# Ternary weights: own buffers for the quantized pieces, weight sums formed on GpSimd, and a reordered change of layers

## Chip, cores and metric

One Trainium2 chip, 8 cores. Every core runs the same program on one of the 8 sequences (4096 tokens of 1024 features), and they exchange nothing. The metric is the device time of the slowest core in microseconds (us).

## What is computed

```python
def attn(x):                       # per sequence
    u = rmsnorm(x) ; Bu = u @ B_w.T            # 1024 -> 256 states
    h_t = lam * h_{t-1} + Bu_t                 # scan over time
    x = x + h @ C_w.T + D_skip * u
    z = rmsnorm(x)
    return x + (silu(z @ w1.T) * (z @ w3.T)) @ w2.T        # 1024 -> 2736 -> 1024

def ffn(x):
    bit = lambda x, w, b: act_quant(rmsnorm(x)) @ weight_quant(w).T + b
    return bit(gelu(bit(x, w1, b1)), w2, b2)               # 1024 -> 4096 -> 1024

x = x + attn(layernorm(x))
x = x + ffn(layernorm(x))
```

`weight_quant` rounds a weight divided by the mean of all |w| to -1, 0 or 1 (ternary). `act_quant` rounds a row to 8 bits by its own largest value.

## The kernel before

**First layer.** The 4096 tokens go through in 16 tiles of 256 tokens (t = 0 to 15, the loops over `t`), each in two halves b = 0, 1. For a tile TensorE (PE) runs 22 slices fs = 0 to 21 of the gated network (`gate_val`, L985, the last slice L978). ScalarE (ACT) applies SiLU (`silu`, L770), VectorE (DVE) multiplies (`gate_val`, L1249). Three PSUM buffers stand between them: slice fs + 3 starts when the product of slice fs is done. Then PE does the way down (`down`, L997, 4 runs of 22 matmuls). Between the slices stand the pieces of the next tile: statistics, scan, the transposes (L1006). After `down` DVE adds (`add_out`, L1257) and takes the statistics of the result (`stats_out`, L1266); GpSimd (POOL) turns them into a scale (`stats_e`, L514 to L519), ACT centres (`centre`, L778), DVE finds the peak and quantizes to integers (`peak`, L1276; `quant`, L1282 to L1305). SyncE (SP) stores the quantized half tile to DRAM (`store_xq`, L358), four rearranging transfers each.

**The weights of the second layer** are quantized on the side, in 128 pieces of 128 x 512: pieces 0 to 63 are the first matrix (f1), pieces 64 to 127 the second (f2), in groups of four (a quad). In tiles 2 to 5 ACT sums |w| (`abs_pieces`, L791). From tile 6 on pieces are made ternary, 13 a tile from tile 7 on: six between the slices (table `TERN`, L267), then three and four around `add_out(t, 0)` at the end of the tile; the last tile has 13 between its slices (L268). A piece goes: POOL loads it (`load_2`, L544) into one of four buffers TQ; DVE scales and rounds it (`step`, L1312), clamps it (L1315); ACT takes the rounding constant off and writes fp8 (`tern_out`, L813); POOL stores it (`store_b`, L549). For f2 DVE also forms four differences a quad (L1324, L1330, L1332, L1338; T1 to T4), since the second product runs as seven block products of a Strassen-Winograd scheme. The fp8 result lies in the TQ buffer itself, so `load_2` of piece i + 3 waits until the store of piece i - 1 has landed:

```python
                q.wait_ge(d_ts[i % NTQ], 16 * (i // NTQ))        # load_2, L543
```

**Second layer.** The tokens go in 32 blocks of 128 (i), two to a pair p. PE runs `up(i)` (L1121): 8 groups g of 8 matmuls over the ternary f1q. DVE scales (`pre`, L1477, which needs the block's scale SC of `scale_in` on POOL, L659), ACT applies GELU and squares (L906, L913), DVE takes the peak (L1486), POOL makes scales (`chain`, L665 to L681), DVE quantizes H (`quant_h`, L1500 to L1305). SP rearranges H into AB by 16 transfers a block (`load_ab`, L426). DVE forms the sums SS (`sums`, L1522), PE runs seven products (`product`, L1149) in the order DN_ORDER, DVE adds each to the output (`take`, L1537), SP stores it (L432).

**The change of layers.** In tile 15 SP loads blocks 0 to 2 of x (`load_xa`, L367), the bias, and f1q (L406, 32 transfers). After the last ternary store PE runs `up(0)`, `up(1)`, the way down of tile 15, then `up(2)`, `up(3)` and the products of pair 0. SP then has, in this order: 32 transfers of `load_ab` (after tile 15's way down), the stores of x, block 3 of x, the quantized tile 15, the residual XO (L415). POOL has `load_f2` (L692), tile 15's `stats_e` and `scale_e`, then `skip_b` (L687), which waits for XO, and among them `scale_in(2)` and `scale_in(3)`. Each engine works its own list in order; a wait holds up all that is behind it.

## Time and profile before

| | |
|---|---|
| median of 3 runs | 2148.26 us (2132.7 to 2220.72) |
| the profiled execution | 2135.91 us |
| its span on the slowest core | 2134.3 us (the cores: 2116.3 to 2134.3) |
| busy over the span | PE 1906.4, DVE 1381.0, ACT 795.9, POOL 606.7 us |
| granted TensorE clock, mean | 0.954 to 0.959 of full speed |

The durations in the prediction are those of the profiled execution. A mean over the span hides that the kernel has stages with different limits, so the time is read tile by tile: the last slice of each tile (L978) is a mark that PE passes once a tile, and the distance of two marks is the period of a tile.

### The profile page before, as it was taken

The numbers are of one execution on the slowest core, as the hardware profiler recorded it, in microseconds if no ns is written. First come the engines' busy times: TensorE is split into PE (matmuls) and PEld (weight loads), VectorE is DVE, ScalarE is ACT, GpSimd is POOL, SyncE is SP. The second block draws the span as 40 slices with busy tenths as digits, with TensorE's granted clock in tenths as the row PEclk, the third lists the DMA queues.
The fourth block names the chain that finished last, engine by engine and source line by source line (L and its number), as shares of the span: only waits on it lengthen the run. The fifth ranks groups of instructions, "written<-read, shape, count | busy, mean of one in ns | idle before, by whom it ended". The sixth has DMA issues, their size and how long they took to land.

```text
span 2134.3 us, 36652 instructions; the slowest of 8 cores (2116.3 to 2134.3 us)
## 1 busy us (share of the span) xinstructions
PE 1906.4 (89%) x11650; PEld 1131.5 (53%) x11650; DVE 1381.0 (65%) x2093; ACT 795.9 (37%) x1702; POOL 606.7 (28%) x1024
## 2 busy tenths in 40 slices
...
GB/s 193 167 81 104 139 159 184 189 128 75 100 95 81 92 99 98 68 118 112 80 106 101 202 107 165 89 89 90 89 89 89 90 89 89 89 90 90 89 80 79
DMA packets 407744, 232.87 MB, mean 109 GB/s; under 512 B 350592, under 2 KB 355712, under 8 KB 406144
## 3 DMA queue, kind: packets, MB, share of 16 engines
...
## 4 chain that ended last, share of the span: by engine, by line
PE 58%; DMA 15%; issue 8%; POOL 6%; DVE 6%; SPq 3%; ACT 3%; DVEq 0%; POOLq 0%; ACTq 0%
PE psO L1149 17%; PE psG L1121 15%; PE psG L985 12%; PE psO L997 5%; PE psBU L1121 5%; DMA f1h<-TQ 5%; DMA f2h<-TQ 4%; SPq L426 3%; DMA w<-w13T 2%; POOL TQ L544 1%; DMA xqh<-R 1%; PE psO L954 1%; PE psBU L936 1%; DVE SM L1178 1%; DMA TQ<-f1T 1%
## 5 line engine op out<-in xcount | busy, mean ns | idle before, releaser
L985 PE MATMUL psG<-ZT,w 128*128 128x256 bf16 x5376 | 651.8, 284 | 118.8 <-DVE GV L1249 106.8
L985 PEld LDWEIGHTS psG<-ZT,w 128*128 128x128 bf16 x5376 | 540.9, 102 | 221.6 <-issue 134.3
L1121 PE MATMUL psG<-f1q,XA 128*128 128x512 fp8e4 x1536 | 347.8, 383 | 30.5 <-DVE PRE L1477 18.9
L906 ACT ACTIVATE H<-PRE 128x512 f16<-128x512 f32 x256 | 160.2, 626 | 428.3 <-DVE PRE L1477 424.0
L1249 DVE TENSOR_TENSOR GV<-GS,psG 128x256 bf16<-128x256 bf16 x336 | 139.5, 416 | 233.8 <-ACT GS L770 225.3
L997 PE MATMUL psO<-w2sb,GV 128*128 128x512 bf16 x1256 | 285.4, 380 | 0.0
L1121 PEld LDWEIGHTS psG<-f1q,XA 128*128 128x128 f16 x1536 | 151.2, 99 | 217.0 <-issue 40.5
L770 ACT ACTIVATE GS<-psG 128x256 bf16<-128x256 f32 x352 | 131.0, 380 | 331.3 <-PE psG L985 326.1
L1149 PE MATMUL psO<-f2q,AB 128*128 128x512 fp8e4 x1024 | 231.1, 379 | 2.3 <-DVE XO L1537 1.1
L997 PEld LDWEIGHTS psO<-w2sb,GV 128*128 128x128 bf16 x1256 | 119.7, 98 | 160.2 <-issue 32.0
L1477 DVE SCALAR_TENSOR_TENSOR PRE<-psG,SC,B1T 128x512 f32<-128x512 f32 x192 | 143.0, 749 | 70.6 <-PE psG L1121 52.8
L1486 DVE TENSOR_REDUCE MX<-H 128x1 f32<-128x512 f16 x256 | 173.8, 679 | 19.3 <-ACT H L906 18.8
L1149 PE MATMUL psO<-f2q,SS 128*128 128x512 fp8e4 x768 | 174.3, 383 | 10.2 <-DVE SS L1522 8.8
L913 ACT ACTIVATE SQJ<-H 128x512 bf16<-128x512 f16 x256 | 161.7, 632 | 40.0 <-ACT H L906 7.5
L665 POOL TENSOR_SCALAR R<-MR 128x1 f32<-128x1 f32 x32 | 17.8, 556 | 542.2 <-DVE MR L1495 542.1
L1149 PEld LDWEIGHTS psO<-f2q,AB 128*128 128x128 f16 x1024 | 99.2, 98 | 126.5 <-issue 9.5
L813 ACT ACTIVATE TQ<-TQ,SM 128x512 fp8e4<-128x512 f32 x112 | 80.7, 721 | 216.3 <-DVE TQ L1315 85.8
L1537 DVE SCALAR_TENSOR_TENSOR XO<-psO,IV,XO 128x512 f32<-128x512 f32 x112 | 81.4, 737 | 83.2 <-PE psO L1149 83.2
L1149 PEld LDWEIGHTS psO<-f2q,SS 128*128 128x128 f16 x768 | 74.7, 99 | 104.8 <-issue 19.6
L1312 DVE TENSOR_SCALAR TQ<-TQ,SM 128x512 f32<-128x512 f32 x128 | 61.9, 483 | 101.7 <-DMA TQ<-f2T 59.3
L1121 PE MATMUL psBU<-f1q,XA 128*128 128x512 fp8e4 x512 | 120.9, 379 | 0.6 <-DVE PRE L1477 0.6
L791 ACT ACTIVATE TQ<-TQ 128x512 f32<-128x512 f32 x128 | 79.8, 626 | 36.7 <-DMA TQ<-f1T 23.3
...
## 6 DMA issues: line engine op xcount, KB each, us to landing
AB<-H SPq DMA_DIRECT2D x512, 64.0 KB, 2.3
...
```

Source lines behind the costliest of these rows:

```text
L770: e.activation(out=GS[n % 3][0:fsz, :], in_=psG[n % 3][0:fsz, 0:TT], func=AF.Silu).then_inc(a_si, 1)
L813: e.activation(out=TB[x], in_=TQ[x][:], func=AF.Identity, bias=NEGM, scale=1.0, saturate=False).then_inc(a_tb, 1)
L906: e.activation(out=H[i % 2][:, g * 512:(g + 1) * 512], in_=PRE[n % 4][:], func=AF.Gelu).then_inc(a_h, 1)
L913: e.activation(out=SQJ[:], in_=H[i % 2][:, g * 512:(g + 1) * 512], func=AF.Square, accum_out=MS8[:, g:g + 1]).then_inc(a_hsq, 1)
L985: mm = e.matmul(psG[n % 3][0:fsz, k * TT:(k + 1) * TT], w13[:, at:at + fsz], ZT[:, c, :], start=(c == 0), stop=(c == NC - 1))
L997: mm = e.matmul(psO[b][:, h * 512:(h + 1) * 512], gvs(t, fs)[:, b * 128:(b + 1) * 128], w2sb[0:fsz, fs, h * 512:(h + 1) * 512], start=(fs ...
L1121: mm = e.matmul(PS6[n % 4][:], xa(i, ch), f1q[:, g, ch, :], start=(ch == 0), stop=(ch == NC - 1))
L1149: mm = e.matmul(psD[BANK[P]], stationary(p, P, ch), f2q[n][:, ch, :], start=(ch == 0 and P in (A11, S1, A12)), stop=(ch == 15), skip_group ...
L1249: e.tensor_tensor(out=gvs(t, fs), in0=GS[n % 3][0:fsz, :], in1=val, op=ALU.mult).then_inc(v_gv, 1)
L1477: e.scalar_tensor_tensor(out=PRE[n % 4][:], in0=PS6[n % 4][:], scalar=SC[i % 2][:], in1=B1T[:, g * 512:(g + 1) * 512], op0=ALU.mult, op1=A ...
L1486: e.tensor_reduce(out=MX8[:, g:g + 1], in_=H[i % 2][:, g * 512:(g + 1) * 512], axis=AX.X, op=ALU.max, apply_absolute_value=True).then_inc( ...
L1537: e.scalar_tensor_tensor(out=x, in0=psD[BANK[P]], scalar=IV[i % 4][:], in1=x, op0=ALU.mult, op1=ALU.add).then_inc(v_dn, 1)
```

## The change

- **Ternary pieces.** DVE's `step` no longer works in place. It compares the loaded piece with half the mean (into TM, fp8), then with minus half the mean, and subtracts, which gives the ternary piece in fp8 in one of four ring buffers RB (the quarters of TQ[3]). ACT's `tern_out` is gone. Three TQ buffers are left for loads; `load_2` of piece i + 3 waits only until DVE has read piece i.
- **Weight sums.** The four differences of a quad are formed by POOL (`sum_2`) from the ternary fp8 pieces, T1 in the fifth RB, T2 and T4 in the sixth, T3 in RB[1].
- **Schedule.** 14 pieces a tile from tile 7 to 14 (seven between the slices, then three and four), and the last 5 in tile 15 at slices 2, 4, 6, 8, 9.
- **Quantized x.** `store_xq` writes rows to a DRAM tensor xrh in one transfer; `turn_xq`, one tile later, rearranges them from DRAM to DRAM in four.
- **Between the layers.** AB[0] lies lower in the memory, so `load_ab(0)` waits for H alone. SP's list is reordered, block 3 of x comes right behind it. ACT issues `load_ab` of the odd blocks after the block's last activation, in the whole second layer. Four SC buffers, so that `scale_in(0)` to `scale_in(3)` come first on POOL. Centre, peak and quantization of tile 15 move into block 2 of the second layer.
- **Last pair.** The products run in the order DN_LAST.

```diff
-DN_ORDER = (0, 4, 5, 1, 6, 2, 3)
-DN_AT = {P: n for n, P in enumerate(DN_ORDER)}
-NTQ = 4
+DN_USUAL = (A11, S1, S2, A12, S3, S4, A22)
+F2Q = {P: n for n, P in enumerate(DN_USUAL)}
+DN_LAST = (A11, A12, S1, S2, S4, S3, A22)
+NTA = 4
+NTQ = 3
...
+    xrh = dram("xrh", [T, D], FP16, "Internal").ap()
...
-    TQ = [sbA(s1, "TQ%d" % i, [128, 512], F32) for i in range(NTQ)]
-    TO = [sbA(s1, "TO%d" % i, [128, 512], FP8) for i in range(3)]
+    TQ = [sbA(s1, "TQ%d" % i, [128, 512], F32) for i in range(NTA)]
+    TO = [sbA(s1, "TO%d" % i, [128, 512], FP8) for i in range(2)]
+    TM = sbA(s1, "TM", [128, 512], FP8)
...
+    RB = [TQ[3][:, 128 * j:128 * (j + 1)].bitcast(FP8) for j in range(4)] + [w[:] for w in TO]
+    RB_OF = {T1: 4, T2: 5, T3: 1, T4: 5}
...
-    f2q = [sbA(s2, "f2q%d" % n, [128, 16, 512], FP8) for n in range(7)]
-    AB = [[sbA(s2, "AB%d%d" % (n, b), [128, 2, 8, 128, 2], FP16) for b in range(2)] for n in range(2)]
+    f2q = [sbA(s2, "f2q%d" % n, [128, 16, 512], FP8) for n in range(2)]
+    AB = [[sbA(s2, "AB0%d" % b, [128, 2, 8, 128, 2], FP16) for b in range(2)]]
+    f2q += [sbA(s2, "f2q%d" % n, [128, 16, 512], FP8) for n in range(2, 7)]
+    AB += [[sbA(s2, "AB1%d" % b, [128, 2, 8, 128, 2], FP16) for b in range(2)]]
...
-    SC = [sbA(s2, "SC%d" % i, [128, 1], F32) for i in range(2)]
+    SC = [sbA(s2, "SC%d" % i, [128, 1], F32) for i in range(4)]
...
-    P2 = {t: range(11 + 13 * (t - 7), 11 + 13 * (t - 6)) for t in range(7, 16)}
+    P2 = {t: range(11 + 14 * (t - 7), min(NPC, 11 + 14 * (t - 6))) for t in range(7, 16)}
...
-    TERN = {t: (2, 6, 9, 14, 15, 17) for t in range(NT)}
-    TERN[NT - 1] = (2, 4, 6, 8, 9, 10, 11, 12, 13, 14, 15, 16, 17)
+    TERN = {t: (2, 6, 9, 14, 15, 17, 18) for t in range(NT)}
+    TERN[P2_FIRST] = (9, 14, 15, 17)
+    TERN[NT - 1] = (2, 4, 6, 8, 9)
...
+    def load_ab(e, q, i):
+        p, b = divmod(i, 2)
+        q.wait_ge(v_hs, i + 1)
+        if p >= 2:
+            q.wait_ge(p_dn, 7 * (p - 1))
+        dst = AB[p % 2][b][:].rearrange("p h c t e -> p (h c) (t e)")
+        src = H[b][:].rearrange("p (k c n) -> p k c n", k=4, n=64)
+        for a in range(4):
+            for k in range(4):
+                e.dma_start(out=dst[32 * k:32 * (k + 1), :, 64 * a:64 * (a + 1)],
+                            in_=src[32 * a:32 * (a + 1), k]).then_inc(d_ab[p % 2][b], 16)
...
+            e.dma_start(out=rows(xrh, 2 * t + b), in_=R[b][:].bitcast(FP16)).then_inc(d_xq[b], 16)
+
+        def turn_xq(t, b):
+            q.wait_ge(d_xq[b], 16 * (t + 1))
             for a in range(4):
-                            in_=R[b][32 * a:32 * (a + 1)].bitcast(FP16).rearrange(
-                                "p (c n) -> p c n", n=64)).then_inc(d_xq[b], 16)
+                            in_=src.rearrange("w (c n) -> w c n", n=64)).then_inc(d_xr[b], 16)
 
...
+            if t > 1:
+                for b in range(2):
+                    turn_xq(t - 2, b)
...
-        q.wait_ge(p_o, NB)
-        for i in range(2):
-            load_ab(i)
+        load_ab(e, q, 0)
+        load_xa(3)
         for b in range(2):
             store_xo(NT - 1, b)
-        load_xa(3)
+        for b in range(2):
+            turn_xq(NT - 2, b)
         for b in range(2):
             store_xq(NT - 1, b)
         for b in range(2):
             q.wait_ge(d_xo[2 + b], 16 * (NT // 2))
         for b in range(2):
-            q.wait_ge(d_xq[b], 64 * NT)
+            turn_xq(NT - 1, b)
         for i in range(2):
             load_xo(i)
         for p in range(1, NB // 2 + 1):
...
-                load_ab(i)
-                load_ab(i + 1)
+                load_ab(e, q, i)
...
-                q.wait_ge(d_ts[i % NTQ], 16 * (i // NTQ))
+                q.wait_ge(v_tn, i - NTQ + 1)
...
-            q.wait_ge(a_tb, PB[i] + 1)
-            e.dma_start(out=weight_part(i), in_=TB[i % NTQ]).then_inc(d_ts[i % NTQ], 16)
+            e.dma_start(out=weight_part(i), in_=RB[i % 4]).then_inc(d_ts[i % 4], 16)
+
+        def sum_2(quad, W, a, b):
+            if quad or W in (T3, T4):
+                q.wait_ge(g_tt, SUM_AT(quad, W))
+            n = RB_OF[W]
+            if W == T1:
+                q.wait_ge(d_ts[4], 16 * quad)
+            if W in (T2, T4):
+                q.wait_ge(d_ts[5], 16 * (2 * quad + (W == T4)))
+            if W == T2:
+                q.wait_ge(g_tt, SUM_AT(quad, T1) + 1)
+            e.tensor_tensor(out=RB[n], in0=RB[a], in1=RB[b], op=ALU.subtract,
+                            saturate=False).then_inc(g_tt, 1)
+            q.wait_ge(g_tt, SUM_AT(quad, W) + 1)
+            e.dma_start(out=sum_part(quad, W), in_=RB[n]).then_inc(d_ts[n], 16)
 
         def step_2(i):
...
+            q.wait_ge(v_tn, i + 1)
+            if i + NTQ < NPC:
+                load_2(i + NTQ)
+            if i < NF1P:
+                store_b(i)
+                return
+            quad, n = divmod(i - NF1P, 4)
+            if n != 1:
+                store_b(i)
+            if n == 1:
+                sum_2(quad, T1, 1, 0)
             elif n == 2:
+                sum_2(quad, T2, 2, 4)
+                sum_2(quad, T3, 2, 1)
+            elif n == 3:
+                sum_2(quad, T4, 3, 5)
...
-                if fs in TERN_STORE[t]:
+                if fs in TERN[t]:
...
+        for i in range(6):
+            q.wait_ge(d_ts[i], STORED[i])
+        for i in range(4):
             scale_in(i)
...
+        stats_e(NT - 1, 0)
         q.wait_ge(p_o, NB)
+        stats_e(NT - 1, 1)
+        load_f2(2)
+        scale_e(NT - 1, 0)
+        load_f2(3)
+        scale_e(NT - 1, 1)
         for n in range(4, 7):
             load_f2(n)
...
-                if fs in TERN_OUT[t]:
-                    tern_out(t, 1)
...
+            if i % 2:
+                load_ab(e, q, i)
...
-            e.tensor_scalar(out=w[:], in0=w[:], scalar1=INV[:, wi:wi + 1], scalar2=MAGIC,
-                            op0=ALU.mult, op1=ALU.add).then_inc(v_tm, 1)
-            q.wait_ge(v_tm, 2 * i + 1)
-            e.tensor_scalar(out=w[:], in0=w[:], scalar1=MAGIC + 1.0, scalar2=MAGIC - 1.0,
-                            op0=ALU.min, op1=ALU.max).then_inc(v_tm, 1)
-            if i < NF1P or i % 4 == 0:
-                return
-            quad = (i - NF1P) // 4
...
+            e.tensor_scalar(out=TM[:], in0=w[:], scalar1=TH[:, 0, wi:wi + 1], scalar2=None,
+                            op0=ALU.is_gt, saturate=False).then_inc(v_tm, 1)
+            q.wait_ge(v_tm, i + 1)
+            if i >= 4:
+                q.wait_ge(d_ts[j], 16 * (i // 4))
+            if i >= NF1P + 4:
+                q.wait_ge(g_tt, SUM_AT(quad_of(i) - 1, (T1, T3, T3, T4)[j]) + 1)
+            e.scalar_tensor_tensor(out=RB[j], in0=w[:], scalar=TH[:, 1, wi:wi + 1], in1=TM[:],
+                                   op0=ALU.is_lt, op1=ALU.subtract, reverse1=True,
+                                   saturate=False).then_inc(v_tn, 1)
...
+                if i == 2 and g in (1, 3):
+                    peak(NT - 1, g // 2)
+                if i == 2 and g in (4, 6):
+                    quant(NT - 1, g // 2 - 2)
...
+            for P in dn_order(p - 1):
                 take(p - 1, P)
```

What stands in the lists of two engines there. POOL, from the two statistics ahead of the end of an f2 tile (L505 before, L520 after) to the first scale of the next: L544/L559 load a piece, L549/L563 store one, L554, L558/L578 store a difference, L575 forms one; L514/L529 begin `stats_e`. Before:

```order
L505 TENSOR_TENSOR SM<-SM,NEGH 128x1
L544 DMA TQ<-f2T 128x512
L549 DMA f2h<-TQ 128x512
L554 DMA f2h<-TO 128x512
L544 DMA TQ<-f2T 128x512
L554 DMA f2h<-TO 128x512
L558 DMA f2h<-TQ 128x512
L549 DMA f2h<-TQ 128x512
L514 TENSOR_SCALAR SM<-SM 128x1
```

After:

```order
L520 TENSOR_TENSOR SM<-SM,NEGH 128x1
L559 DMA TQ<-f2T 128x512
L563 DMA f2h<-TQ 128x512
L575 TENSOR_TENSOR TO<-TQ,TO 128x512
L578 DMA f2h<-TO 128x512
L575 TENSOR_TENSOR TQ<-TQ 128x512
L578 DMA f2h<-TQ 128x512
L559 DMA TQ<-f2T 128x512
L563 DMA f2h<-TQ 128x512
L575 TENSOR_TENSOR TO<-TQ,TO 128x512
L578 DMA f2h<-TO 128x512
```

The differences stand in POOL's list ahead of the statistics, each between the loads.

SP between the layers, from f1q on: L426/L359 is `load_ab`, L367/L395 a block of x, L358 the quantized x, L381 its rows and L387 their rearrangement. Before:

```order
L406 DMA f1q<-f1h 32x4x1024 x32
L438 DMA B2T<-b 128x1024
L426 DMA AB<-H 32x16x64 x32
L353 DMA xoh<-X 128x1024 x2
L367 DMA XA<-xqh 32x1024 x4
L358 DMA xqh<-R 512x1x64 x8
L415 DMA XO<-xoh 128x1024 x2
```

After:

```order
L437 DMA f1q<-f1h 32x4x1024 x32
L454 DMA B2T<-b 128x1024
L359 DMA AB<-H 32x16x64 x16
L395 DMA XA<-xqh 32x1024 x4
L377 DMA xoh<-X 128x1024 x2
L387 DMA xqh<-xrh 512x64 x8
L381 DMA xrh<-R 128x1024 x2
L387 DMA xqh<-xrh 512x64 x8
L446 DMA XO<-xoh 128x1024 x2
```

Block 3 of x has 16 transfers ahead of it instead of 34, and the residual XO has eight rearrangements more ahead of it. The other 16 of `load_ab` stand in ACT's list, behind the last activation of an odd block.

## Rows read from the trace of the kernel before

**Rows 1.** Windows: length, busy PE, PEld, DVE, ACT, POOL; clock, DMA, GB/s.
```profile
1416.00:2036.00 620.00, 618.89 (x2859) 278.10 (x2858) 489.58 (x634) 253.71 (x576) 167.69 (x192) 1.00 0.43 91
```
**Rows 2.** Timeline (start, us): last slice of tiles 5, 6, 11, 14, 15.
```profile
447.28 1.04 PE L978 MATMUL psG<-ZT,w 128*112 128x256 bf16 x8
...
512.93 1.04 PE L978 MATMUL psG<-ZT,w 128*112 128x256 bf16 x8
...
893.84 1.04 PE L978 MATMUL psG<-ZT,w 128*112 128x256 bf16 x8
...
1121.41 1.04 PE L978 MATMUL psG<-ZT,w 128*112 128x256 bf16 x8
...
1224.59 1.05 PE L978 MATMUL psG<-ZT,w 128*112 128x256 bf16 x8 [0.81 <-DVE GV L1249]
```
**Rows 3.** Timeline, the end of tile 7 and the start of tile 8.
```profile
606.41 0.49 DVE L1312 TENSOR_SCALAR TQ<-TQ,SM 128x512 f32<-128x512 f32 x1 [3.03 <-DMA TQ<-f1T]
...
607.06 0.54 POOL L544 DMA_DIRECT2D TQ<-f1T  x1 [2.69 <-DMA f1h<-TQ]
...
609.74 5.41 PE L985 MATMUL psG<-ZT,w 128*128 128x256 bf16 x48
...
617.86 6.89 PE L985 MATMUL psG<-ZT,w 128*128 128x256 bf16 x48 [2.71 <-DVE GV L1249]
...
628.46 1.15 ACT L778 ACTIVATE T<-X,SM 128x1024 f32<-128x1024 f32 x1 [10.79 <-POOL SM L519]
...
630.62 5.58 PE L985 MATMUL psG<-ZT,w 128*128 128x256 bf16 x32 [5.87 <-DVE GV L1249]
```
**Rows 4.** By source line: instructions, their ns (least/median/most).
```profile
L1324 DVE TENSOR_TENSOR TO<-TQ x16: 691/692/693, 872.5 to 1217.5; 128x512 fp8e4<-128x512 f32 x16
L687 POOL TENSOR_TENSOR XO<-XO,B2T x32: 2332/2353/2366, 1323.8 to 2081.4; 128x1024 f32<-128x1024 f32 x32
```
**Rows 5.** By source line and timeline: POOL and DVE at once, second layer.
```profile
L670 POOL TENSOR_SCALAR MR<-MR,R x32: 301/302/1363, 1244.9 to 2075.5; 128x1 f32<-128x1 f32 x32
...
1398.38 1.28 DVE L1500 TENSOR_SCALAR H<-H,G 128x4096 f16<-128x4096 f16 x1
...
1402.39 4.66 POOL L687 TENSOR_TENSOR XO<-XO,B2T 128x1024 f32<-128x1024 f32 x2
...
1406.64 1.50 DVE L1500 TENSOR_SCALAR H<-H,G 128x4096 f16<-128x4096 f16 x1
```
**Rows 6.** Waits of DVE in tile 15: total, times, longest.
```profile
DVE TQ L1312 <- DMA TQ<-f2T: 38.3, 9, 10.0
```
**Rows 7.** Timeline and DMA issues: f1q in tile 15.
```profile
1181.42 22.10 SPq L406 DMA_DIRECT2D f1q<-f1h  x32
...
f1q<-f1h SPq DMA_DIRECT2D x32, 128.0 KB, 9.0
```
**Rows 8.** Timeline and chain that ended last, between the layers.
```profile
1274.56 34.53 SPq L426 DMA_DIRECT2D AB<-H  x32
...
1296.03 5.66 PE L1121 MATMUL psG<-f1q,XA 128*128 128x512 fp8e4 x16 [14.59 <-DVE PRE L1477]
...
1316.67 7.31 PE L1121 MATMUL psG<-f1q,XA 128*128 128x512 fp8e4 x24 [10.35 <-DMA XA<-xqh]
...
1346.66 13.97 PE psO L1149 x64
```
**Rows 9.** Timeline of one pair in the second layer.
```profile
1403.54 21.15 SPq L426 DMA_DIRECT2D AB<-H  x32
...
1409.58 2.31 DVE L1305 STREAM_TRANSPOSE H<-H 128x2048 f32<-128x2048 f32 x1
...
1419.19 0.63 ACT L906 ACTIVATE H<-PRE 128x512 f16<-128x512 f32 x1 [24.26 <-DVE PRE L1477]
```
**Rows 10.** Timeline, the last pair.
```profile
2105.37 1.23 DVE L1522 TENSOR_TENSOR SS<-AB 128x2048 f16<-128x2048 f16 x1 [11.28 <-DMA AB<-H]
...
2106.75 9.93 PE L1149 MATMUL psO<-f2q,SS 128*128 128x512 fp8e4 x32 [8.78 <-DVE SS L1522]
```

More of the change, by code:

```diff
@@ L214, in build @@
     d_xq = [sem("d_xq%d" % b) for b in range(2)]
-    d_tq = [sem("d_tq%d" % i) for i in range(NTQ)]
+    d_xr = [sem("d_xr%d" % b) for b in range(2)]
+    d_tq = [sem("d_tq%d" % i) for i in range(NTA)]
     d_tw = [sem("d_tw%d" % i) for i in range(NTQ)]
-    d_ts = [sem("d_ts%d" % i) for i in range(NTQ)]
-    d_to = [sem("d_to%d" % i) for i in range(3)]
+    d_ts = [sem("d_ts%d" % i) for i in range(6)]
     a_set = sem("a_set")
@@ L234, in build @@
     v_tn = sem("v_tn")
[L235 to L236 removed]
+    g_tt = sem("g_tt")
     v_qr = sem("v_qr")
@@ L292, in chunks, with dn_order, dn_at, quad_of @@
         return ap.rearrange("p (c t) -> p c t", c=NC)
-    TB = [w[:, 0:128].bitcast(FP8) for w in TQ]
-    PB = {i: i if i < NF1P else NF1P + 3 * ((i - NF1P) // 4) + (0, None, 1, 2)[i % 4]
-          for i in range(NPC) if i < NF1P or i % 4 != 1}
-    def SUM_AT(i, W):
-        return 4 * ((i - NF1P) // 4) + (T1, T2, T3, T4).index(W)
+    def dn_order(p):
+        return DN_LAST if p == NB // 2 - 1 else DN_USUAL
+    def dn_at(p, P):
+        return 7 * p + dn_order(p).index(P)
+    F1_STORED = [16 * (NF1P // 4)] * 4 + [0, 0]
+    STORED = [16 * (NPC // 4)] * 4 + [16 * (NPC - NF1P) // 4, 32 * (NPC - NF1P) // 4]
+    def quad_of(i):
+        return (i - NF1P) // 4
+    def SUM_AT(quad, W):
+        return 4 * quad + (T1, T2, T3, T4).index(W)
     def piece(ap, i):
@@ L311, in weight_part, with sum_part @@
         return f2h[(B11, None, B22, B21)[n], quad]
-    def sum_part(i, W):
-        return f2h[W, (i - NF1P) // 4]
+    def sum_part(quad, W):
+        return f2h[W, quad]
     def xa(i, ch):
@@ L401, in sync_prog @@
                     q.wait_ge(p_val, NG * t + (5 if g == 0 else 9 if g < 5 else 13))
-                    for i in range(NTQ):
-                        q.wait_ge(d_ts[i], 16 * (NF1P // 4))
+                    for i in range(4):
+                        q.wait_ge(d_ts[i], F1_STORED[i])
                     part = f1h[g].rearrange("a r t -> (a r) t")
@@ L696, in pool_prog @@
         q.wait_ge(p_val, NG * NT)
-        for i in range(3):
-            q.wait_ge(d_to[i], 16 * ((NPC - NF1P) // 4))
-        for i in range(NTQ):
-            q.wait_ge(d_ts[i], 16 * (NPC // 4))
-        for i in range(2):
+        for i in range(6):
+            q.wait_ge(d_ts[i], STORED[i])
+        for i in range(4):
             scale_in(i)
-        for n in range(4):
+        for n in range(2):
             load_f2(n)
@@ L781, in load_abs @@
         def load_abs(i):
-            e.dma_start(out=TQ[i % NTQ][:], in_=piece(FT[PIECES[i][0]], i)).then_inc(
-                d_tq[i % NTQ], 16)
+            e.dma_start(out=TQ[i % NTA][:], in_=piece(FT[PIECES[i][0]], i)).then_inc(
+                d_tq[i % NTA], 16)
         def abs_pieces(t, n):
```

201 lines of the change are left out of this document (51 added, 150 removed).

## The prediction

> **What bounds the kernel now.** I read the waits of PE tile by tile first, then the timeline where they lie, then the lists of the engines that PE waits for. Most of the second layer is bound by PE alone: 618.89 of 620.00 us busy at full clock, 2859 matmuls at 0.217 us [rows 1]. Nothing in the change can win there, something can be lost. The first layer is different. The last slice of tile 6 starts 65.65 us after that of tile 5: that is a tile whose end has no ternary pieces. The five periods from tile 6 to tile 11, whose ends have f1 pieces, take 380.9 us, 76.2 each. The three from 11 to 14, with f2 pieces, take 227.6, 75.9 each. The last takes 103.2 [rows 2]. So the pieces cost about 10 us a tile, and 37 in the last.
>
> Why they do shows at a tile's end [rows 3]. A slice takes 1.80 us (5.41 for three). POOL may load piece i + 3 only when the store of piece i - 1 has landed (it waited 2.69 us for one), so the seven pieces at the end go at one in some 3.8 us; DVE, in order, waits 3.03 us for such a load with the output addition of the half tile behind it; and POOL reaches the scale of the second half (`stats_e`) so late that ACT's centring waits 10.79 us with the next SiLU behind it. PE then waits 2.71 and 5.87 us for the products. In tile 15, where SP's f1q crowds the same loads, DVE waits 38.3 us for pieces [rows 6].
>
> The second hole lies between the layers: from the end of tile 15's way down (1274.5, where SP may start `load_ab`) to the first product (1346.66) are 72.1 us, for 16 groups of `up`. PE waits 14.59 us for the scale SC(2), which stands on POOL behind f2q and tile 15's statistics, then 10.35 for block 3 of x, which stands on SP behind 34.53 us of `load_ab` [rows 8], and again for SC(3).
>
> **Sum, against the profiled execution of 2135.9 us** (span 2134.3; the median of the runs shown is 2148.3, 0.6% above, and I forecast a run like the profiled one).
>
> *Five f1 periods: 380.9 to 332.5, -48.* POOL's step is now a load and a store, 2 x 0.54 us [rows 3], with no landing to wait for; the seven take about 8 us instead of 27, less than the way down that covers them. The buffers now free when DVE has read them. The price is on DVE. The comparison isn't in the trace: 0.49 as the scaling [rows 3] or, written as fp8, up to 0.69 as the difference [rows 4]; I take 0.5. The subtraction has two inputs and fp8 out, 0.69 [rows 4]. With 0.2 for two waits on itself a piece is 1.4 us, was 1.1 with waits; 14 pieces are 20 us against 14. DVE is busy two thirds of the span, and PE has three buffers, 5.4 us, between. With three buffers the last of four pieces after `add_out(t, 0)` still waits 1 us or so for its load. I take 66.5; bounds 65.65 and 76.2. ACT loses 13 passes a tile, which nothing waited for in the middle of a tile.
>
> *Three f2 periods: 227.6 to 222, -6.* A GpSimd difference of 128x512 isn't in the trace. The addition of 128x1024 takes 2.35 us [rows 4], half is 1.18; fp8 could make it cheaper, down to half that, or dearer, so 0.6 to 2.4, and I take 1.2. A quad on POOL is 11 issues of 0.54 and four differences, with waits 11 us, and just four steps stand between the two statistics at a tile's end: `stats_e(t, 1)` comes some 8 us later than with f1 pieces, ACT's centring holds SiLU, PE stalls 4 to 6 us and loses clock. Besides, POOL and DVE hinder each other: a POOL instruction of 0.30 us takes 1.36 under a DVE one, and DVE's pass of 1.28 took 1.50 where it met the end of POOL's addition [rows 5]. Here 14 differences a tile, 17 us, meet a DVE that is busy two thirds of the span already and has 20 us of pieces a tile. I take 74; bounds 66.5 (all hidden) and 65.65 + 17 = 83 (all in the way).
>
> The Trainium skill (SBUF - State Buffer, section "SBUF: two separate sides") says that the pair of ports which VectorE and GpSimd share is an exclusive lock: whichever instruction starts first has it for its whole length, against VectorE instructions in a two-port mode or with two SBUF inputs. Rows 5 agree in both directions. By a rule of pure lock the three periods would be near the upper bound, 249 instead of 222; by one of free overlap 200.
>
> *Tile 15: 103.2 to 68, -35.* Five pieces, loaded before f1q begins, instead of 13. It begins with an f2 end (as 74), but has no work for a next tile (transposes, states), which I put at 4 to 6 us, an estimate. Bounds 62 and 74.
>
> *f1q, +8.* Before, its 32 issues ran from 1181.4 for 22.1 us and landed 9 later [rows 7], 31 us, under the stalls of tile 15. That cover is gone. It still follows the quantization of tile 14 at slice 7, with 10 issues for it and 12 for blocks 0 to 2 of x ahead, at 0.69 us each (22.1 / 32) 15 us. The last group is there 46 us after slice 7; PE wants it after 14 slices and 7 groups, 25 + 12 = 37. 9, less what the issues are shorter: 8; bounds 0 and 15.
>
> *Between the layers: 72.1 to 29.5, -43.* SC(0) to SC(3) are made first, block 3 of x comes behind 16 transfers that run under the way down, `load_ab(1)` goes through ACT in the same time. What is late next: XO, needed by the first `take`, behind the two rearrangements: 22 issues at 0.69 make 15 us, and some 10 for tile 15's quantization, so it is issued 25 us into this stretch and needed at 31. 16 x 8 x 0.217 = 27.8, and I add 1.7. Bounds 27.8 and 45.
>
> *ACT issues `load_ab`, 0.* SP's 32 issues take 21.15 us, 0.66 each. DVE is through with the second H at 1409.58 + 2.31 = 1411.9; 16 issues on ACT then end at 1422.5, 3.3 us behind 1419.19, where ACT's next GELU was, after an idle of 24.26 [rows 9]. Behind it on DVE stands the third `pre`. PE runs on over four PSUM buffers and would wait only for a GELU about 2 us later still. So nothing; bounds 0 and 15 pairs x 3.3 = 50.
>
> *Last pair, -7.* PE waits 8.78 us for the sums and runs slow after it (9.93 for 32 matmuls instead of 6.9) [rows 10], 11.8 together. DVE's two quantizations lie 8.3 us apart (1398.38 and 1406.64 [rows 5]), so that ACT's half ends 2.3 us before SP's second half did; and a second product, 3.5 us, fits in the gap. Bounds 3 and 11.8.
>
> Sum: -48 -6 -35 +8 -43 -7 = -131, 2005 us. The rows of quantized x free R by one transfer instead of four; I count nothing for it, nor for the second write and read of 8 MB.
>
> **Rivals.**
> *All hidden* (0.13). Differences short or beside DVE, f1q in time: f2 periods 66.5 (-22), tile 15 at 62 (-6), f1q 0 (-8): 1969. For it: PE's buffers. Against: rows 5.
> *The port* (0.17), POOL's differences and DVE's passes keep each other out nearly always [rows 5]. f2 periods 82, tile 15 at 74, f1 pieces with an fp8 comparison of 0.69 at 68.5: 24 + 6 + 10 = 40 more, 2045.
> *ACT's queue* (0.09). An issue costs more than 0.78 us there, (1424.4 - 1411.9) / 16; at 0.9 a pair loses 2 us or more and with the wake of the stall 4, 60 in all: 2065. For it: the same transfers took 34.53 / 32 = 1.08 us in the crowded stretch [rows 8]. Against: 0.66 in the steady state [rows 9].
> *The change doesn't free the loads* (0.04). POOL itself comes late, since each step waits for DVE's, and with three buffers the end of a tile goes on as before: f1 and f2 periods as they were, 54 more, 2059.
> *Slower than before* (0.02). ACT's issues again, from 12.5 + 131 / 15 = 21.2 us for 16, 1.33 us an issue: each pair then stalls PE by 8.7 us or more, which eats all of the gain. At 1.51 it is 2% slower, 2179.
> *Forecast* (0.55), its own range 1985 to 2025.
>
> **How the numbers follow.** 1965 to 2052 holds the forecast, the first two rivals and part of the third. A measurement of this kernel tells about 2% from no change, 43 us. Faster by more, under 2093: all but the slower rival and the tails of ACT's queue, 0.94. Within: 0.04. Slower: 0.02.
>
> **What would show it.** In the profile after: the marks of the last slices 66 to 67 us apart in f1 tiles and 72 to 76 in f2 tiles, no wait of POOL for a store and none over 1.5 us of DVE for a load; GpSimd differences of about 1.2 us, longer where they meet DVE; tile 15 at 68; PE waiting for f1q some us in `up(0)`; 16 groups without a hole; ACT's 16 issues in 10.6 us and PE still 99.8% busy in the second layer. Wrong it is if PE waits once in each pair, if DVE's slices fall behind in f1 tiles too, or if f1q keeps PE for over 15 us.

## The result, and the profile after the change

The changed kernel takes 2129.26 us (median of 18 runs, 2121.8 to 2276.28) beside 2135.15 us of the kernel before (18 runs): ratio 0.9961, interval 0.9948 to 0.9974. Some executions run several per cent longer, with a lower granted clock on one or both halves of the chip: times are medians of all executions (for E13, of which half ran so, the two others are given), ratios and intervals are of the others alone. By the 2% that the prediction takes for a clear difference the time hasn't changed; the interval puts the gain at 0.4%, and not at 6%. The forecast of 2005 us and its range from 1965 to 2052 are missed.

The profiled execution has a span of 2120.2 us, 14.1 less than before. The same marks, last slice of tiles 5, 6, 11, 14 and 15 in the timeline (beside [rows 2]):

```profile
441.18 1.04 PE L971 MATMUL psG<-ZT,w 128*112 128x256 bf16 x8
...
505.39 1.04 PE L971 MATMUL psG<-ZT,w 128*112 128x256 bf16 x8
...
826.17 1.04 PE L971 MATMUL psG<-ZT,w 128*112 128x256 bf16 x8
...
1049.86 1.04 PE L971 MATMUL psG<-ZT,w 128*112 128x256 bf16 x8
...
1121.96 1.04 PE L971 MATMUL psG<-ZT,w 128*112 128x256 bf16 x8
```

At the last of these marks the changed kernel is 102.6 us ahead. By stages, with what was forecast:

| stage | before | after | change | forecast |
|---|---|---|---|---|
| start to tile 6's mark | 512.9 | 505.4 | -7.5 | 0 |
| five f1 periods | 380.9 | 320.8 | -60.1 | -48 |
| three f2 periods | 227.6 | 223.7 | -3.9 | -6 |
| tile 15 | 103.2 | 72.1 | -31.1 | -35 |
| last slice to the way down | 30.0 | 50.0 | +20.0 | +8 |
| way down to pair 1's first product | 137.3 | 122.7 | -14.6 | -43 |
| 13 pairs | 677.1 | 762.2 | +85.1 | 0 |
| end | 65.4 | 63.3 | -2.1 | -7 |

So the first layer gave somewhat more than forecast, and the second layer, where nothing was counted, took most of the gain back. Windows, in the columns of [rows 1], of an f1 tile, an f2 tile and the second layer:

```profile
568.00:631.00 63.00, 63.00 (x493) 46.16 (x491) 51.78 (x85) 19.35 (x35) 28.53 (x54) 1.00 0.43 125
900.00:976.00 76.00, 67.31 (x491) 47.83 (x490) 59.95 (x85) 18.81 (x35) 49.87 (x81) 0.93 0.37 110
1300.00:2050.00 750.00, 685.32 (x3066) 301.56 (x3064) 544.10 (x672) 254.65 (x602) 181.63 (x207) 0.97 0.42 82
```

The f1 tile is bound by PE alone, which is busy for 63.00 of 63.00 us. In the second layer PE is busy for 91% instead of 99.8 [rows 1], and its granted clock is 0.97 instead of 1.00. Timeline of one pair there (compare [rows 9]):

```profile
1541.26 5.64 POOL L702 TENSOR_TENSOR XO<-XO,B2T 128x1024 f32<-128x1024 f32 x2
1542.17 11.30 SPq L359 DMA_DIRECT2D AB<-H  x16
1544.80 3.18 DVE L1484 TENSOR_SCALAR H<-H 128x4096 f16<-128x4096 f16 x1
1550.53 16.59 ACTq L359 DMA_DIRECT2D AB<-H  x16
1553.58 3.27 SPq L451 DMA_DIRECT2D out<-XO  x2
...
1557.00 3.94 SPq L395 DMA_DIRECT2D XA<-xqh  x4
1561.04 1.05 SPq L446 DMA_DIRECT2D XO<-xoh  x2
1567.29 0.63 ACT L900 ACTIVATE H<-PRE 128x512 f16<-128x512 f32 x1 [33.72 <-issue]
1568.09 0.69 DVE L1467 TENSOR_REDUCE MX<-H 128x1 f32<-128x512 f16 x1 [8.22 <-ACT H L900]
...
1569.59 3.06 PE L1114 MATMUL psG<-f1q,XA 128*128 128x512 fp8e4 x8 [3.67 <-DVE PRE L1458]
```

ACT needs 16.59 us for its sixteen issues, SP beside it 11.30. GELU begins at 1567.29, right behind them. ACT has done no arithmetic for 33.72 us there, 24.26 before [rows 9], so GELU comes 9.5 us later. DVE's maximum has waited 8.22 us for it with the next `pre` behind it, and PE 3.67 us for that. The eight matmuls after it take 3.06 us, others of this line 1.89. SP's output stores, XA and XO run at the same time; in the kernel before they stood behind all 32 issues of `load_ab` on one queue. The issues by source line (count, least/median/most in ns):

```profile
L359 SPq DMA_DIRECT2D AB<-H x256: 585/620/2367, 1171.6 to 2081.2; - x128
L359 ACTq DMA_DIRECT2D AB<-H x256: 592/733/2805, 1186.3 to 2092.3; - x128
```

The waits of ACT and PE from 1300 us to the end (total, times, longest):

```profile
ACT H L900 <- issue: 432.5, 13, 34.8
...
PE psG L1114 <- DVE PRE L1458: 39.2, 13, 4.7
...
PE psO L1142 <- DVE XO L1517: 28.6, 25, 2.4
```

The least duration of an ACT issue is that of SP; the median and the tail are longer. From its issue to its landing (when the data has arrived) a transfer of SP takes 2.3 us, one of ACT 4.4, in the median.

Between the layers two waits remain. The first is for f1q (timeline, compare [rows 7]):

```profile
1094.02 9.50 SPq L381 DMA_DIRECT2D xrh<-R  x2
...
1116.62 29.94 SPq L437 DMA_DIRECT2D f1q<-f1h  x32
...
1129.40 5.50 PE L1114 MATMUL psG<-f1q,XA 128*128 128x512 fp8e4 x16 [6.40 <-DMA f1q<-f1h]
...
1141.88 3.57 PE L1114 MATMUL psG<-f1q,XA 128*128 128x512 fp8e4 x8 [6.99 <-DMA f1q<-f1h]
```

The second is for the first addition (`take`), which needs XO (timeline, compare [rows 8]):

```profile
1216.22 14.91 SPq L387 DMA_DIRECT2D xqh<-xrh  x8
1231.17 1.07 SPq L446 DMA_DIRECT2D XO<-xoh  x2
...
1235.57 4.63 POOL L702 TENSOR_TENSOR XO<-XO,B2T 128x1024 f32<-128x1024 f32 x2 [17.18 <-DMA XO<-xoh]
...
1243.21 0.16 DVE L1475 TENSOR_REDUCE MR<-MX 128x1 f32<-128x8 f32 x1 [11.49 <-POOL IV L696]
...
1246.94 6.45 PE L1142 MATMUL psO<-f2q,SS 128*128 128x512 fp8e4 x16 [13.83 <-DVE XO L1517]
```

POOL's addition waits 17.18 us for XO, with the scales of `chain` behind it; DVE waits 11.49 for these with its own addition (`take`) behind, and PE 13.83 for that.

In the kernel before, the first and the third product of pair 0 (timeline):

```profile
1338.37 3.62 PE L1149 MATMUL psO<-f2q,AB 128*128 128x512 fp8e4 x16
...
1346.66 3.61 PE L1149 MATMUL psO<-f2q,SS 128*128 128x512 fp8e4 x16 [1.22 <-DVE XO L1537]
```

And the end of an f2 tile (compare [rows 3]):

```profile
914.32 2.03 DVE L1315 SCALAR_TENSOR_TENSOR TQ<-TQ,SM,TM 128x512 fp8e4<-128x512 f32 x1 [0.17 <-DVE TM L1308]
914.69 1.11 POOL L575 TENSOR_TENSOR TO<-TQ 128x512 fp8e4<-128x512 fp8e4 x1
...
924.69 1.15 ACT L792 ACTIVATE T<-X,SM 128x1024 f32<-128x1024 f32 x1 [11.43 <-POOL SM L534]
...
930.97 7.07 PE L978 MATMUL psG<-ZT,w 128*128 128x256 bf16 x48 [4.15 <-DVE GV L1242]
```

ACT's centring waits 11.43 us for POOL's scale there, and PE 4.15 us behind it.

### The profile page after: what moved, and what is told of

It reads as the page before. It is cut to its first block, busy times and chain, and to the rows that moved or that the text cites. A ratio compares the mean times of both kernels' runs of the same rounds, so it can differ in the third digit from the quotient of the medians.

```text
span 2120.2 us, 36629 instructions; the slowest of 8 cores (2098.9 to 2120.2 us)
## 1 busy us (share of the span) xinstructions
PE 1901.2 (90%) x11650; PEld 1123.9 (53%) x11650; DVE 1445.1 (68%) x2030; ACT 716.3 (34%) x1590; POOL 676.2 (32%) x1087
## 3 DMA queue, kind: packets, MB, share of 16 engines
q0 software_dynamic: 19968, 70.01, 13.6%
## 4 chain that ended last, share of the span: by engine, by line
PE 42%; DVE 16%; ACTq 11%; issue 10%; DMA 8%; POOL 7%; ACT 4%; SPq 1%; DVEq 0%; POOLq 0%
PE psG L978 14%; ACTq L359 11%; PE psG L1114 8%; PE psO L990 7%; PE psO L1142 5%; PE psBU L1114 3%; DMA w<-w13T 2%; DVE H L1484 2%; DVE H L1298 2%; ACT H L900 2%; DMA xrh<-R 1%; DVE XO L1517 1%; DVE PRE L1458 1%; DVE H L1481 1%; POOL TO L575 1%
## 5 line engine op out<-in xcount | busy, mean ns | idle before, releaser
L978 PE MATMUL psG<-ZT,w 128*128 128x256 bf16 x5376 | 623.7, 277 | 59.0 <-DVE GV L1242 46.3
L978 PEld LDWEIGHTS psG<-ZT,w 128*128 128x128 bf16 x5376 | 528.5, 99 | 146.6 <-issue 73.0
L1114 PE MATMUL psG<-f1q,XA 128*128 128x512 fp8e4 x1536 | 358.9, 390 | 57.2 <-DVE PRE L1458 43.8
L1142 PE MATMUL psO<-f2q,SS 128*128 128x512 fp8e4 x768 | 180.8, 391 | 37.6 <-DVE XO L1517 33.7
L1142 PEld LDWEIGHTS psO<-f2q,SS 128*128 128x128 f16 x768 | 75.9, 100 | 137.5 <-issue 54.9
L1114 PE MATMUL psBU<-f1q,XA 128*128 128x512 fp8e4 x512 | 127.4, 394 | 3.2 <-DVE PRE L1458 2.2
L1315 DVE SCALAR_TENSOR_TENSOR TQ<-TQ,SM,TM 128x512 fp8e4<-128x512 f32 x128 | 110.3, 862 | 26.6 <-DVE TM L1308 24.4
L1517 DVE SCALAR_TENSOR_TENSOR XO<-psO,IV,XO 128x512 f32<-128x512 f32 x112 | 79.2, 735 | 66.7 <-PE psO L1142 66.2
L702 POOL TENSOR_TENSOR XO<-XO,B2T 128x1024 f32<-128x1024 f32 x32 | 86.3, 2720 | 17.2 <-DMA XO<-xoh 17.2
```

The costliest lines, as they stand in the source:

```text
L978: mm = e.matmul(psG[n % 3][0:fsz, k * TT:(k + 1) * TT], w13[:, at:at + fsz], ZT[:, c, :], start=(c == 0), stop=(c == NC - 1))
L1114: mm = e.matmul(PS6[n % 4][:], xa(i, ch), f1q[:, g, ch, :], start=(ch == 0), stop=(ch == NC - 1))
L1142: mm = e.matmul(psD[BANK[P]], stationary(p, P, ch), f2q[F2Q[P]][:, ch, :], start=(ch == 0 and P in (A11, S1, A12)), stop=(ch == 15), skip_ ...
L1315: e.scalar_tensor_tensor(out=RB[j], in0=w[:], scalar=TH[:, 1, wi:wi + 1], in1=TM[:], op0=ALU.is_lt, op1=ALU.subtract, reverse1=True, satur ...
```

## The experiments

All ratios are to the kernel before, timed on the same chip. "Pair" is the mean distance of the starts of SP's `load_ab` over 12 or more pairs. The profiled executions are compared by the marks above. A "period" is the distance of two marks.

### The second layer: who issues `load_ab`

**E1, the odd blocks on SP again.**

```diff
-            if i % 2:
+            if i == 1:
                 load_ab(e, q, i)
...
                 load_ab(e, q, i)
+                load_ab(e, q, i + 1)
```

> The changed kernel (2129.3 us), with the arrangement of the odd blocks from block 3 on issued by SP again, right behind that of the even block; block 1 stays on ACT. Theory (ACT's sixteen issues, 13.3 to 16.7 us instead of 10.6, hold GELU back in every pair and cost 13 x 6.5 = 85 us): 2045 us, 2030 to 2060; a pair takes 52.1 to 52.5 us instead of 58.6, and the wait of ACT's first GELU of a pair is gone. Rival 1 (POOL's residual addition beside DVE and the new order of scales cost the pair): 2110 to 2130, a pair stays over 57 us. Rival 2 (the residual XO, loaded late, is what PE waits for in each pair): unchanged or longer, since SP is then busier: 2125 to 2140.

Measured: 2034.85 us, 0.9543 (0.9518 to 0.9568). A pair takes 52.7 us. In the window 1300 to 1950 PE is busy for 641.28 of 650 us at full clock, and ACT's wait (from 1250 to 1950) is one for `pre` again:

```profile
1300.00:1950.00 650.00, 641.28 (x2962) 287.89 (x2961) 524.74 (x648) 255.29 (x580) 172.71 (x194) 1.00 0.42 91
...
ACT H L901 <- DVE PRE L1459: 413.5, 127, 37.4
```

The rivals fall. The 13 pairs take 684.6 us: 77.6 of the 85.1 us are gone, 7.5 stay.

**E2, that part alone, on the kernel before** (`if i >= 3 and i % 2: load_ab(e, q, i)` behind ACT's last activation, SP the even blocks).

> The kernel before (2135.2 us), with one part of the change alone: ACT issues the arrangement of the odd blocks from block 3 on, behind the block's last activation. Theory (ACT's issues cost the second layer 85 us, whatever else is changed): 2220 us, 2200 to 2240. Rival 1 and 2 (other parts of the change cost it): 2130 to 2145. If only a part of the 6.5 us a pair comes from these issues, the time lies between and says how much.

Measured: 2228.79 us, 1.0453 (1.0425 to 1.0481); a pair takes 60.0 us instead of 52.1. This one edit costs 4.5% here and, by the two ratios of E1 and the changed kernel, 4.4% there.

**E3 and E12, what runs beside ACT's issues.** E3 holds all of SP back:

```diff
                 load_ab(e, q, i)
+                q.wait_ge(*moved(i + 1))
             for j in range(i - 2, i):
                 store_out(j)
```

E12 only the loads of XA and XO:

```diff
+                if i > 2:
+                    q.wait_ge(*moved(i - 1))
                 if i + 2 < NB:
                     load_xa(i + 2)
```

> The changed kernel, but in the second layer SP issues nothing while ACT issues its sixteen: SP waits until the odd block's arrangement has landed before it stores the output and loads XO and XA of the next pair. Theory A (ACT's issues are slowed by SP's transfers and issues running beside them): an ACT issue takes 0.66 to 0.70 us again, sixteen 10.6 to 11.2, a pair falls from 58.6 to 52 to 54 us, 2045 to 2075 in all. Theory B (an issue on ACT costs about 1 us by itself there, or what hurts is that ACT issues at all): the sixteen stay at 13.3 to 16.7 us, the pair at 58 us, 2115 to 2135.

> The changed kernel (2129.3 us), but in the second layer SP holds back only the loads of x and of the residual until ACT's sixteen transfers have landed; the two output stores go at once, beside them. With all of SP held back it was 2049.2 us and ACT's sixteen took 11.4 us instead of 16.6. Theory A (the loads, eight XA transfers of small rows and XO, slow ACT's issues): 2045 to 2070 us, sixteen in 11.4 to 12.5. Theory B (the output stores, 512 KB each pass, do): 2100 to 2130, sixteen in over 14. Both by halves: between.

Timeline of one pair of E3 (16 issues, and the GELU behind them):

```profile
1525.31 11.41 ACTq L359 DMA_DIRECT2D AB<-H  x16
1536.88 0.63 ACT L901 ACTIVATE H<-PRE 128x512 f16<-128x512 f32 x1 [28.54 <-issue]
```

And of E12:

```profile
1534.44 13.61 ACTq L359 DMA_DIRECT2D AB<-H  x16
1537.92 3.74 SPq L451 DMA_DIRECT2D out<-XO  x2
1548.21 0.63 ACT L902 ACTIVATE H<-PRE 128x512 f16<-128x512 f32 x1 [30.75 <-issue]
```

The issues are those of the pairs between 1300 and 1900 us.

| | ACT's sixteen, us | landing, us | pair, us | time, us | ratio |
|---|---|---|---|---|---|
| changed | 14.3 to 16.7 | 4.4 | 58.5 | 2129.26 | 0.9961 |
| E12, loads held | 13.3 to 13.9 | 3.1 | 56.2 | 2086.58 | 0.9781 (0.9764 to 0.9799) |
| E3, all of SP held | 11.1 to 11.7 | 2.6 | 53.8 | 2049.24 | 0.9600 (0.9567 to 0.9632) |
| E1, ACT issues none | - | 2.3 (SP) | 52.7 | 2034.85 | 0.9543 |

The pair follows the length of ACT's issues. With SP silent an issue on ACT costs 0.70 us, about what SP's costs; beside SP's transfers up to 1.04. So theory A of E3 holds, and in E12 it is both by halves: 2.3 us a pair go with the loads, 2.4 more with the stores.

The Trainium skill (DMA: Bandwidth & Descriptors, section "Issuing engines are not separate DMA queues") says that issuing from several engines saves just the sequencer's time of the issue, usually small beside the transfer. The trace agrees with the first half: SP's own row of issues falls from 21.15 us [rows 9] to 11.30. For one transfer the second half holds too, 0.66 us of issue beside 2.3 to the landing. For sixteen in a row it doesn't: their issues take 10.5 us or more, and the last one lands 2.3 us behind.

**E16, the rest, 0.6 us a pair.** On the fastest kernel (E15 below) DVE quantizes the second block behind A12's addition again, `P in (A11, A12)`, not behind S2's.

> As the fastest kernel so far (1989.6 us), but DVE quantizes the second block of a pair behind the addition of A12, as in the kernel before, instead of behind that of S2. A pair takes 52.66 us there and took 52.08 before, and PE waits 0.6 us in each for the addition of A12, which stands behind a quantization that POOL's addition lengthens (3.18 us instead of 1.23). Theory (the moved quantization is the rest of the second layer's loss): 52.1 us a pair, 13 to 15 x 0.58 = 8 us, 1980 to 1984 us. Rival (POOL's addition beside DVE is what counts, wherever the quantization stands): 52.5 us or more, 1987 to 1992.

Measured: 1989.23 us, 0.9317 (0.9289 to 0.9344), against 0.9316 of E15. A pair falls from 52.66 to 52.32, and PE's waits for XO (8.6 us in 14 between 1250 and 1900) no longer stand among its longest. POOL's two additions take 4.66 us again instead of 5.64. That lies between theory and rival: about half of the 0.6 is explained. In the time of the whole it isn't resolved.

### The f2 tiles

**E4, E9, E8.** E4 lets POOL form 4 of 512 columns of each sum and leaves out the other 508; E9 leaves them out only for the seven pieces at a tile's end. Both set the two buffers of the sums to zero once. E8 (on E1) has DVE form all sums behind each piece, at full width. In E9, where w is 4 or 512 (E4 has 4 everywhere):

```diff
-            e.tensor_tensor(out=RB[n], in0=RB[a], in1=RB[b], op=ALU.subtract,
+            e.tensor_tensor(out=RB[n][:, 0:w], in0=RB[a][:, 0:w], in1=RB[b][:, 0:w], op=ALU.subtract,
```

> The changed kernel (2129.3 us), with POOL's four differences of a quad over 4 of 512 columns instead of all: 508 columns of each weight sum are left out, and the two buffers of the sums are set to zero once ahead of them; the instructions, their waits and their stores stand where they stood. Theory (POOL's time in the differences, and VectorE kept off the port meanwhile, make the three periods of tiles 12 to 14 and tile 15's beginning longer than those of the f1 tiles, 74.6 against 62.8 us): the periods fall to 63 to 66 us, some 28 us in all, 2095 to 2105. Rival (the waits and the issues of POOL, 11 a quad, do it, not the arithmetic): the periods stay at 71 us or more, 2118 to 2130.

> The changed kernel (2129.3 us), with POOL's differences over 4 of 512 columns only for the seven pieces at the end of a tile; those between the slices, and all in tile 15, are whole. 508 columns of about half of the sums are left out. With all of them tiny the three f2 periods are 65.6 to 66.2 us instead of 74.6, and the whole 48.5 us shorter. Theory (POOL comes late to the statistics at a tile's end because the differences stand ahead of them, and ACT's centring with the next SiLU waits for it): these seven carry nearly all, periods of 66 to 68 us, 2083 to 2095. Rival (the port: VectorE is kept out by the differences wherever they stand, and the half between the slices costs its half): 69 to 72 us, 2098 to 2115.

> The changed kernel with the odd arrangements on SP again (2034.9 us), and the four differences of a quad formed by DVE from the fp8 pieces, behind each piece, instead of by POOL (T4 lies in the buffer of T1); POOL only stores them. At 0.69 us each 14 differences put 10 us on DVE in an f2 tile, and POOL's 15 us and the locks go. Theory (the late statistics on POOL and the port are what an f2 tile pays): periods of 66 to 71 us instead of 74.6, 2005 to 2025. Rival (DVE's own time is what an f2 tile lacks, so that POOL's differences are the cheaper place): periods of 75 us or more, 2035 to 2055.

| | three f2 periods | tile 15 | time, us | ratio |
|---|---|---|---|---|
| changed | 73.7, 75.9, 74.1 | 72.1 | 2129.26 | 0.9961 |
| E4, all tiny | 65.6, 66.2, 65.7 | 61.5 | 2080.76 | 0.9771 (0.9756 to 0.9786) |
| E9, those at the end tiny | 69.5, 69.1, 68.5 | 66.7 | 2104.22 | 0.9853 (0.9826 to 0.9881) |
| E8, on DVE (E1: 0.9543) | 69.9, 74.0, 69.2 | 66.6 | 2016.24 | 0.9442 (0.9423 to 0.9461) |

Waits between the marks of tiles 11 and 14, in the changed kernel:

```profile
ACT T L792 <- POOL SM L534: 55.7, 6, 11.4
...
PE psG L978 <- DVE GV L1242: 25.9, 11, 4.1
```

And in E9:

```profile
ACT T L802 <- POOL SM L540: 31.7, 6, 8.7
...
PE psG L988 <- DVE GV L1252: 13.3, 9, 2.3
```

POOL's arithmetic costs 8.7 us of an f2 tile: 5.5 by the seven pieces at the end, where the statistics stand behind them, 3.2 between the slices, where nothing waits for POOL. E9's rival was the nearer (69 to 72), and its time lies in the rival's range. The port is the likely cause of the 3.2: of DVE's 128 subtractions 11 take 1.79 to 2.41 us instead of 0.75 in the changed kernel, all of them in f2 tiles, and none over 0.81 in E4. But no run has full differences without the port. The remaining 3 us over an f1 tile (65.8 to 62.8) stay in E4, and no run takes them apart.

E4 gave more than forecast, 41 us by the ratios instead of 28. In the profiles the three periods give 26.2 and tile 15 10.6. f1q gives nothing: it starts 10.3 us earlier in tile 15, which is 10.6 shorter, and PE waits 13.6 us for it instead of 14.5. E8's theory holds (periods of 71.0 us in the mean, 2005 to 2025 us): DVE's 0.69 us a difference is cheaper than POOL's 1.11.

### Between the layers

**E5** (on E1) puts the blocks of x, the bias and f1q ahead of `store_xq(14)` and `turn_xq(13)` in tile 15; **E6** (on E1) loads XO earlier:

```diff
+        q.wait_ge(a_v, 2 * NT)
+        load_xo(0)
+        store_xq(NT - 1, 0)
+        load_xo(1)
+        store_xq(NT - 1, 1)
         for b in range(2):
             turn_xq(NT - 1, b)
-        for i in range(2):
-            load_xo(i)
```

> The changed kernel with the odd arrangements on SP again (2034.9 us), and in tile 15 SP loads blocks 0 to 2 of x, the bias and f1q ahead of the store of tile 14's quantized rows and the rearrangement of tile 13's, which nothing needs so soon. Theory (f1q is late because its 32 transfers stand behind those ten issues and behind the quantization of tile 14 at slice 7): PE's 14.5 us of waits for f1q in up(0) go, 50 us from the last slice to the way down become 30 to 34, 2015 to 2021 us. Rival (the gates on PE's slices 5, 9 and 13 and the crowd of POOL's f2q loads keep it late): at least 8 us of the waits stay, 2025 to 2035.

> The changed kernel with the odd arrangements on SP again (2034.9 us), and between the layers SP loads the residual XO of block 0 as soon as its place is free (tile 15 centred) and that of block 1 behind the first store of quantized rows, ahead of the rearrangements of tile 15. Theory (PE's 13.8 us before the second product of pair 0 are the wait for XO, which SP issues only behind the store's landing and eight rearrangements): the wait falls to 0 to 3 us, 2019 to 2026 us. Rival (what the first take waits for is POOL's addition or the scales of pair 0, and XO is not the last): 2030 to 2037.

Measured: E5 2018.73 us, 0.9479 (0.9465 to 0.9493), no wait for f1q left (E1: 13.8 us). E6 2025.18 us, 0.9511 (0.9496 to 0.9525); PE's wait is 2.73 us instead of 13.77. Both theories hold.

**E14** (on E1) stores quantized x in four transfers from R, as before.

> The changed kernel with the odd arrangements on SP again (2034.9 us), and the quantized rows of x stored by four rearranging transfers out of R as in the kernel before; xrh and the transfers within DRAM are gone. The forecast had f1 periods of 66.5 us with 65.65 as the floor, they are 62.8 to 64.4. Theory (the floor itself was a wait for R, which one transfer instead of four has removed): the tiles without f2 pieces go back to 65 to 67 us, 10 tiles and more by some 3 us, 2060 to 2080 us. Rival (R's release has nothing to do with it, the period falls because POOL and DVE come earlier to the statistics): 62.8 to 64.4 again, 2025 to 2040 us, less since 8 issues a tile and 8 MB each way are gone.

Measured: 2051.72 us, 0.9609 (0.9586 to 0.9632), and the f1 periods stay: 62.8 to 64.8 in tiles 7 to 10. The theory fails, the rival holds for the periods, though the time lies over its range. The loss lies ahead of tile 5, whose mark is at 446.95 instead of 433.60 us. That mark varies by 7 to 13 us between the cores of one execution, so the mean over the eight cores is the better measure: 440.2 instead of 429.7. The rows of x are worth about 10 us, in tiles 2 to 5. The floor of the f1 tiles is PE.

### The parts together

**E10** is E1, E5, E6 and E8; **E11** the same with DVE forming the differences at a tile's end only; **E13** E10 with the last T4 in TM; **E15** E10 with the bias and the first five parts of f1q let go at slice ten (the first at five, the others at nine before):

```diff
-                    q.wait_ge(p_val, NG * t + (5 if g == 0 else 9 if g < 5 else 13))
+                    q.wait_ge(p_val, NG * t + (10 if g < 5 else 13))
```

> Four edits together on the changed kernel: the odd arrangements on SP again, f1q early, XO early, the differences on DVE. Alone on top of the first they gave 16.1, 9.7 and 18.6 us. If they are independent, and f1q's longer wait beside the faster tiles (19.8 us there) goes with f1q early: 1980 to 1992 us. If XO and f1q only uncover the next wait: 1993 to 2005.

> As the kernel with four edits, but DVE forms only the differences of the seven pieces at a tile's end; those between the slices, and all in tile 15, are POOL's as in the changed kernel. Theory (between the slices POOL's differences cost nearly nothing, DVE's 5 us a tile there do): f2 periods 67 to 70 us against 71.0 with all on DVE, 3 to 10 us faster than that kernel. Rival (the port costs between the slices as much as DVE's own time): the same within 3 us, or slower.

> As the kernel with four edits (1993.0 us), but the very last difference T4 is written to the comparison's buffer TM, which nothing uses any more, instead of T1's, whose store DVE waited 4.6 us for in tile 15 beside the early f1q (tile 15 took 71.4 us, with f1q late 66.6). Theory (this wait is what f1q early gave back): tile 15 falls to 66 to 68, 1987 to 1990 us. Rival (f1q's transfers crowd the loads of the last pieces as well, and the next wait is one for a load): 1990 to 1994.

> As the kernel with four edits (1993.0 us), but the bias and the first five parts of f1q wait until PE has done ten slices of tile 15 instead of five and nine, which is behind the last piece. What the last test showed: the wait in tile 15 is for the store of the previous T4 (5.9 us, at the first difference of the last quad), not of T1. Theory (f1q's transfers beside it hold that store up): the wait goes, tile 15 falls from 71.4 to 66 to 68 us, and f1q is still in time, since its 32 issues end some 10 us before the way down of tile 15: 1986 to 1990 us. Rival 1 (the loads of x's blocks do it, not f1q): tile 15 stays over 70. Rival 2 (f1q comes late again): tile 15 at 67 but PE waits 5 us or more in up(0), 1991 to 1996.

| | f2 periods | tile 15 | time, us | ratio |
|---|---|---|---|---|
| E10 | 70.0, 72.9, 69.2 | 71.4 | 1993.01 | 0.9345 (0.9330 to 0.9360) |
| E11 | 70.8, 74.6, 71.7 | 71.9 | 1996.42 | 0.9355 (0.9338 to 0.9373) |
| E13 | 69.9, 73.2, 69.2 | 72.2 | 1996.71, 2002.31 | 0.9365 (0.9338 to 0.9392) |
| E15 | 69.9, 73.0, 69.2 | 68.3 | 1989.62 | 0.9316 (0.9290 to 0.9341) |

E10 came out 1 us over the range for independent parts, at the lower end of the other. E11's rival holds. E13's theory fell: moving T4 left the wait, as E13's timeline of tile 15 shows:

```profile
1084.34 0.69 DVE L1326 TENSOR_TENSOR TO<-TQ 128x512 fp8e4<-128x512 fp8e4 x1 [5.94 <-DMA f2h<-TO]
1085.51 5.83 PE L977 MATMUL psG<-ZT,w 128*128 128x256 bf16 x32 [6.00 <-DVE GV L1241]
```

DVE's waits of E15 in that tile:

```profile
DVE TO L1325 <- DMA f2h<-TO: 2.2, 2, 1.7
```

The first difference of the last quad waits for the store of the T4 before it, which f1q's transfers hold up. With f1q let go later the wait is 1.7 us and tile 15 takes 68.3; PE doesn't wait for f1q. Over the eight cores tile 15 takes 71.6 us in the mean in E10, 67.7 in E15 and 68.2 in E16, which has the same gate, and 66.7 in E8, where f1q is late. So the theory holds for the tile; the times of E10 and E15 have overlapping intervals. E15 beats both kernels, by 6.8% and 6.5%.

## Why the prediction was wrong, by its steps

- **ACT issues `load_ab`, 0: this step failed, by 77.6 us of the 85.1 that the pairs lost.** It took 0.66 us an issue from a stretch where one queue worked alone, and held the crowded 1.08 [rows 8] for a case of its own, "ACT's queue" (0.09), since the steady state showed 0.66. But the same edit empties SP's queue earlier and lets its stores and loads run beside ACT. The crowding is made by the change (E3, E12). The mechanism of that rival was right, and its 60 us too small: the issues took up to 1.04 us, and each pair lost 6.0 us by them (E1) and 0.6 by something else, of which the order of DVE's quantization is about half (E16).
- **Between the layers, -43: mis-sized, -14.6.** The length before was misread: 72.1 us runs to the third product (1346.66), the first starts at 1338.37, after 64.0. So 8 us of the 43 were never there, and the place of the XO wait, behind the second product, fell outside what was looked at. From `up(2)` to the first product it now takes 34.3 us (forecast 29.5), with 5.9 us of waits for `pre`. XO was put at 25 us in and in time; it is issued 39.4 us in. The quantization of tile 15 was put at 10 us, and its second half is stored only 24.0 us in; that store then took 10.0 us to land, with the last rearrangements behind it. PE waited 13.83 us (E6).
- **f1q, +8: +20, above its bound of 15.** 29.94 us of issues instead of 22.1 [rows 7], for which no run shows the reason. They stand behind the store of tile 14's rows and the rearrangement of tile 13's; ahead of these no wait is left (E5).
- **Five f1 periods, -48: -60.** The mechanism held: a subtraction of 0.75 us and a comparison of 0.49 (forecast 0.69 and 0.5), and no stall. The floor of 65.65 was too high: PE alone allows 62.8, as the window of the f1 tile shows, and the mean period, 64.2, lies below the bound.
- **Three f2 periods, -6: -3.9; tile 15, -35: -31.1.** The size is right in part by luck. An f2 tile was put 7.5 us over an f1 tile (74 to 66.5); it is 11.8 over one (74.6 to 62.8), and the floor under both is lower. The differences take 1.11 us (forecast 1.2), and DVE's instructions are held up where they meet them.
- **Quantized x in rows, 0:** the first five tiles are about 10 us shorter by it (E14). The profiled slowest core shows 6.1 of them at tile 5's mark; over the eight cores that mark comes 10.1 us earlier than before.
- **Last pair, -7: -2.1.** PE still waits 1.60, 3.92 and 1.12 us in it, for AB, SS and XO. No run took this apart.

Not settled: what in SP's transfers makes an issue on ACT longer, why f1q's issues take longer, and how the cost of POOL's differences splits between lateness and port.
